# Cross-attention with a gate, one core: last value store, first value rows and second x asked for elsewhere in the queues, first product by parts, first value tile cast sooner

### Which function is being tuned?

```
qp = x @ Wq + bq;  kp = ctx @ Wk + bk;  vp = ctx @ Wv + bv
w = softmax(qp @ kp.T / sqrt(512));  a = w @ vp
gate = concat(qp, a) @ Wg + bg
out = (a * mask) * sigmoid(gate) + x
```

### Which lines change?

- **SyncE.** In the last round the loads of `v_ext` of batch 0 come ahead of the last v store; x of batch 1 is gone from this queue; both last vg stores come ahead of `v_ext` of batch 1.
- **ScalarE.** Its queue issues the four DMAs of x of batch 1, in round k = 9, after the cast of vT and ahead of that of v. It waits for `xT_lo` before them.
- **First product g.** By parts: for each chunk the high-by-high matmuls of all four banks, then high by low, then low by high, each set with a wait of its own. The filling matmuls are 10, not 12.
- **ctxT.** Both engines halve all of ctxT before wqg, and the first mt product waits for ctxT chunk by chunk.
- **First value tile.** ScalarE casts its high part before the last mt evacuation, GpSimd subtracts before the wg2 halves.

```
 for k in range(KT):                              # SyncE
-    store_v(k)
     if k == KT - 1:
         sync.wait_ge(job_done, J["v", KT - 1] + 1)
         wait_stored(2)
         load_vext(0)
-        sync.wait_ge(xT_lo, C)
-        load_xT(1)
+    store_v(k)
     if k >= 1:
         store_vg(k - 1)
...
+store_vg(KT - 1)
 load_vext(1)
-store_vg(KT - 1)

-for _ in range(12):                              # TensorE
+for _ in range(10):
     pe.matmul(turn_ps[:, :], zeros[:, 0:P], zeros[:, :], start=True, stop=True)
 for c in range(C):
-    pe.wait_ge(qk_lo, 2 * c + 2)
-    for cc in range(C):
-        last = products(bank[bank_of(J["g", cc])][:, :], ..., (c,))
+    for n, (s, m) in enumerate(PRODUCTS):
+        if n == 0:
+            pe.wait_ge(qk_hi, 2 * c + 2)
+        else:
+            pe.wait_ge(qk_lo, 2 * c + n)
+        for cc in range(C):
+            last = pe.matmul(bank[bank_of(J["g", cc])][:, :], wkT[:, s, c, cc * P:(cc + 1) * P], wqT[:, m, c, :],
+                             start=(c == 0 and n == 0), stop=(c == C - 1 and n == 2))
...
-pe.wait_ge(ctxT_lo, C)
 for m in range(MB * C):
...
+    for c in range(C):
+        if m == 0:
+            pe.wait_ge(ctxT_lo, c + 1)
+        last = products(ps[:, 0:MCOLS], ..., (c,))

 for c in range(C):                               # ScalarE; DVE likewise
     act.wait_ge(ctxT_in[c], 16)
     hi(ctxT[:, HI, c], ctxT_raw[:, c], ctxT_hi)
+for c in range(C):
     job_hi_of(("wqg", c), wqg[:, HI, c], bank[bank_of(J["wqg", c])][:, :])
...
 for m in range(MB * C):
     k = m % C
+    if m == MB * C - 1:
+        v_hi_of(0)
     act.wait_ge(job_done, J["mt", m] + 1)
...
 for k in range(KT + 1):
     if k >= 2:
         vT_hi_of(k - 1)
-    if k < KT:
-        (cast of v of tile k)
+    if k == KT - 1:
+        act.wait_ge(xT_lo, C)
+        for c in range(C):
+            act.dma_start(x_raw[:, c], io["xT"][1, :, c]).then_inc(xT_in[c], 16)
+    if 1 <= k < KT:
+        v_hi_of(k)

+v_lo_of(0)                                       # GpSimd
 for c in range(1, C, 2):
     pool.wait_ge(wg2_hi, c + 1)
     lo(wg2[:, LO, c], wg2_raw[:, c], wg2[:, HI, c], wg2_lo[1])
 for k in range(KT + 1):
-    if k < KT:
-        (low part of v of tile k)
+    if 1 <= k < KT:
+        v_lo_of(k)
```

More of the change, by code:

```diff
@@ L337, in _ @@
             pe.wait_ge(zeros_made, 1)
-            for _ in range(12):
+            for _ in range(10):
                 pe.matmul(turn_ps[:, :], zeros[:, 0:P], zeros[:, :], start=True, stop=True)
             for c in range(C):
-                pe.wait_ge(qk_lo, 2 * c + 2)
-                for cc in range(C):
[L343 to L346, removed]
+                for n, (s, m) in enumerate(PRODUCTS):
[6 more added lines that the diff above has]
+                                         start=(c == 0 and n == 0), stop=(c == C - 1 and n == 2))
+                        if c == C - 1 and n == 2:
+                            last.then_inc(job_done, 1)
             for k in range(C):
@@ L368, in _ @@
                     pe.wait_ge(job_drained, J["g", C - 1] + 1)
-                products(ps[:, 0:MCOLS], lambda s, c: g_s[:, s, c, k * P:(k + 1) * P],
-                         lambda s, c: ctxT[:, s, c, mcols(m)]).then_inc(job_done, 1)
+                for c in range(C):
+                    if m == 0:
+                        pe.wait_ge(ctxT_lo, c + 1)
+                    last = products(ps[:, 0:MCOLS], lambda s, c: g_s[:, s, c, k * P:(k + 1) * P],
+                                    lambda s, c: ctxT[:, s, c, mcols(m)], (c,))
+                last.then_inc(job_done, 1)
             def turn_v(k):
@@ L506, in _, with v_hi_of @@
                 hi(ctxT[:, HI, c], ctxT_raw[:, c], ctxT_hi)
+            for c in range(C):
                 job_hi_of(("wqg", c), wqg[:, HI, c], bank[bank_of(J["wqg", c])][:, :])
             act.wait_ge(dots_made, DOT["wqbk", C - 1] + 1)
+            def v_hi_of(k):
+                n = KROWS[k]
+                act.wait_ge(job_drained, J["v", k] + 1)
+                if k >= 2:
+                    act.wait_ge(v_stored[k % 2], 16 * (k // 2))
+                hi(v_st[k % 2][0:n, HI, 0:D], v_f[0:n, :], v_hi)
             for m in range(MB * C):
                 k = m % C
+                if m == MB * C - 1:
+                    v_hi_of(0)
                 act.wait_ge(job_done, J["mt", m] + 1)
@@ L777, in _, with v_lo_of @@
                 lo(wv[:, LO, c], wv_raw[:, c], wv[:, HI, c], wv_lo)
+            def v_lo_of(k):
+                n = KROWS[k]
+                pool.wait_ge(v_hi, k + 1)
+                lo(v_st[k % 2][0:n, LO, 0:D], v_f[0:n, :], v_st[k % 2][0:n, HI, 0:D], v_lo)
+            v_lo_of(0)
             for c in range(1, C, 2):
@@ L781, in _ @@
             for k in range(KT + 1):
-                if k < KT:
-                    n = KROWS[k]
-                    pool.wait_ge(v_hi, k + 1)
-                    lo(v_st[k % 2][0:n, LO, 0:D], v_f[0:n, :], v_st[k % 2][0:n, HI, 0:D], v_lo)
+                if 1 <= k < KT:
+                    v_lo_of(k)
                 if k in (7, 8):
```

### What did one profiled run look like?

The page is one execution under the profiler, slowest core; times in us unless marked ns, Lnnn a source line. Parts: engine busy times, 40 slices in busy tenths (PEclk is TensorE's granted clock), DMA queues, the critical chain, the costliest instruction groups (busy, mean ns, idle before and its releaser), DMA issues.

```text
span 427.9 us, 5238 instructions
## 1 busy us (share of the span) xinstructions
PE 413.0 (97%) x1876; PEld 328.7 (77%) x1876; DVE 228.9 (53%) x404; ACT 144.9 (34%) x251; POOL 123.9 (29%) x96
## 2 busy tenths in 40 slices
PE   8999998999997699999999999999999999999996
PEld 4879986888775487877878778787777878778784
DVE  4686556555560465464555636465464554736453
ACT  5554242234222142332414424142332414424121
POOL 0004115445824050522505134050532505134000
PEclk9999998999999799999999999999999999999999
DMA  8975433368599467759586785958759586685412
GB/s 276 392 271 222 142 86 147 149 215 281 197 254 286 151 209 260 205 206 283 192 264 196 226 241 205 283 191 251 197 215 291 187 256 201 222 245 201 164 51 98
DMA packets 42934, 92.11 MB, mean 215 GB/s; under 512 B 4780, under 2 KB 4780, under 8 KB 42268
## 3 DMA queue, kind: packets, MB, share of 16 engines
q1 hardware_dynamic: 42332, 90.72, 64.7%
q10 hardware_dynamic: 576, 1.05, 0.7%
HBM read 64.75 MB, written 27.00 MB: 214 GB/s over the span
## 4 chain that ended last, share of the span: by engine, by line
PE 84%; DMA 4%; SPq 3%; POOL 2%; ACT 2%; DVE 2%; issue 2%; ACTq 0%; DVEq 0%
PE bank L424 40%; PE bank L325 27%; PE bank L454 3%; PE bank L455 3%; PE bank L448 3%; PE bank L447 3%; DMA v_dram<-v_st 3%; PE bank L436 2%; POOL v_st L764 1%; DMA wqT_raw<-in_wqT 1%; PE bank L395 1%; POOL wg L764 1%; POOL xT L764 1%; SPq L271 1%; PE bank L377 1%
## 5 line engine op out<-in xcount | busy, mean ns | idle before, releaser
L424 PE MATMUL bank<-wqg,xT 128*128 128x512 f32 x768 | 194.3, 399 | 0.0
L424 PEld LDWEIGHTS bank<-wqg,xT 128*128 128x128 f32 x768 | 143.7, 190 | 31.0
L764 POOL TENSOR_TENSOR xT<-x_raw,xT 128x512 fp32r<-128x512 f32 x64 | 87.1, 1388 | 187.8 <-ACT xT L487 187.8
L727 DVE SCALAR_TENSOR_TENSOR prod_sb<-tanh_sb,bank 128x512 f32<-128x512 f32 x64 | 43.9, 686 | 82.9 <-ACT tanh_sb L571 82.9
L571 ACT ACTIVATE tanh_sb<-bank 128x512 f32<-128x512 f32 x64 | 38.2, 598 | 127.6 <-PE bank L448 119.4
L738 DVE SCALAR_TENSOR_TENSOR out_sb<-prod_sb,half_mask,x_rows 128x512 f32<-128x512 f32 x64 | 54.5, 851 | 1.7
L325 PE MATMUL bank<-xT,mt 128*77 128x512 f32 x192 | 47.1, 394 | 1.7 <-POOL xT L764 1.7
L325 PEld LDWEIGHTS bank<-xT,mt 128*77 128x77 f32 x192 | 27.8, 146 | 17.7 <-POOL xT L764 2.1
L487 ACT ACTIVATE xT<-x_raw 128x512 fp32r<-128x512 f32 x64 | 35.3, 622 | 4.0 <-DMA x_raw<-in_xT 4.0
L325 PE MATMUL bank<-wv,ctxT 128*128 128x512 f32 (+1 forms) x120 | 31.8, 416 | 0.0
L325 PE MATMUL bank<-wg,vT 128*128 128x512 f32 (+1 forms) x120 | 29.6, 393 | 0.0
(11 more groups left out here) (73 smaller groups left out, 362.9 us busy)
## 6 DMA issues: line engine op xcount, KB each, us to landing
x_raw<-in_xT SPq DMA_DIRECT2D x64, 256.0 KB, 10.1
x_rows<-in_x SPq DMA_DIRECT2D x32, 512.0 KB, 5.4
out_y<-out_sb SPq DMA_DIRECT2D x64, 256.0 KB, 3.8
v_ext<-v_dram SPq DMA_DIRECT2D x32, 308.0 KB
v_dram<-v_st SPq DMA_DIRECT2D x18, 512.0 KB, 3.2
v_ext<-v_dram SPq DMA_DIRECT2D x16, 180.0 KB
ctxT_raw<-in_ctxT SPq DMA_DIRECT2D x4, 624.0 KB, 10.5
ctx_rows<-in_ctx SPq DMA_DIRECT2D x4, 616.0 KB
```

The lines of the kernel that those rows point to most:

```text
L424: pe.matmul(gate_ps[n % 3][:, :], xT[b % 2][:, s, c, q], wqg[:, m, c, :], start=(c == 0 and (s, m) == PRODUCTS[0]), stop=False)
L727: dve.scalar_tensor_tensor(prod_sb[:, n % 2, :], tanh_sb[:, n % 2, :], 1.0, attn_ps[n % 2][:, :], ALU.add, ALU.mult).then_inc(prod_made, 1)
L764: pool.tensor_tensor(dst, src, f32(hi_), ALU.subtract).then_inc(made, 1)
```

### How fast was the old version?

| | us |
|---|---|
| Median of 3 runs | 429.19 (427.93 to 429.38) |
| Profiled execution, its own time | 429.65 |
| Its span | 427.9 |
| TensorE busy (matmuls) | 413.0, 97% of the span |
| TensorE weight loads | 328.7 |
| DVE busy | 228.9 |
| ScalarE busy | 144.9 |
| GpSimd busy | 123.9 |
| Mean granted TensorE clock | 0.987 of full |

### What was expected?

TensorE, busy 97% of the span, was taken as the bound, so only its waits and half-clock stretches could be won. Terms 0.45 + 0.60 + 1.2 + 1.7 + 8.0 = 12.0 off 429.65 gave 417.7 us, range 414.8 to 421.6.

### Did it help?

Change in run time: -2.8%.

| | us |
|---|---|
| Median before, run beside it | 428.81 (427.93 to 429.38, 4 runs) |
| Median with the change | 416.81 (416.75 to 416.89, 4 runs) |
| Ratio | 0.9722, 95% interval 0.9703 to 0.9741 |
| Profiled execution, its own time, and its span | 416.89, 415.1 |
| Mean granted TensorE clock | 1.0 of full (0.987 before) |

The change gives 2.8%, 12.0 us (11.1 to 11.5 against the medians of the kernel before beside the later kernels). The forecast was 417.7, in a range from 414.8 to 421.6. First the page of the changed kernel: busy times, and the chain that ended last by engine.

The account below looks back on a forecast made before the run.

Parts of the forecast that it names:

- wait of 1 to 3 us for `v_ext`: Sign of a right forecast: TensorE would wait once, 1 to 3 us, for the first `v_ext` in batch 0.
- First product, -0.45: Program start: the first wkT product starts 0.81 us sooner, half of it lost to the slow clock; -0.45 us.
- ctxT ahead of wqg, -0.60: Before mt: casting all ctxT ahead of wqg removes TensorE's wait for ctxT's last low quarter; -0.60 us.
- First value tile, -1.2 and -1.7: Near 66 us: earlier casts cut TensorE's wait from 1.6 to 0.4, -1.2 us; no clock fall behind it, -1.7 us.
- Start of batch 0, 4.0 sooner: Batch 0's first gate product at 119.4 instead of 123.36, 4.0 us sooner through the early parts.
- ScalarE's issues, nothing: End of value phase: four x issues on ScalarE cost 2.0 us within 2.4 slack, so they stay hidden.
- Batch 0, -8.0: Batch 0 takes 20.5 us instead of 28.54, mostly by ending waits for the last store and x; -8.0 us.
- The wait of 1.8 for `v_ext`: Batch 0: with x asked first, TensorE waits 1.8 us for the first `v_ext` instead of 1.1.
- x's 4.0 us ahead of `v_ext`: Batch 0 loads: of the 4.0 us for x, some 2.2 would still delay the first `v_ext`.
- The last store: Batch 0: it lands at 135.4 in the old times, due at 138.0, so TensorE no longer waits 3.8 us.
- The share of 6 us for the second `v_ext`: DMA queue: of 8.4 us from x whole to last store landed, 6 put on the second `v_ext`; bounds 4.2, 8.4.
- no wait: Rival: x is served while the DMA engines are free, so `v_ext` costs TensorE no wait; 415.9 us, chance 0.14.

Follow-up runs that it names:

- vT ahead: The changed kernel with only ScalarE's cast of vT of tile 1 moved ahead of that of vg of tile 0; 415.77 us.
- one cast ahead: The changed kernel with vT of tile 1 cast before vg of tile 0, and batch 1's first x cast before the probabilities' high parts; 416.08 us.
- tile late: The changed kernel with only the first value tile's casts put back behind the wg2 halves on ScalarE and GpSimd; 417.74 us.
- the four profiles named: Changed kernel with first value tile, first product or ctxT order put back, or vT and one x cast moved ahead; 417.74, 417.06, 416.73, 416.08 us.
- even pieces: The kernel before with only each `v_ext` load cut into eight DMAs of 64, 13, 64, 13, 16, 3, 32 and 45 rows; 421.27 us.
- tail alone: The changed kernel with first product, ctxT order and first value tile put back, the chunk-wise ctxT wait kept; 418.94 us.
- store ahead: The kernel before with only the last vg store moved ahead of the second `v_ext` on SyncE; 421.53 us.

### Why was the prediction right, and where its terms were not?

The forecast was 0.9 from the median, and the mechanism of its largest term is shown: the last store moved ahead, moved back, or freed of uneven pieces moves the first tanh, and the time with it. Of the signs named, two failed: there was no wait of 1 to 3 us for `v_ext`, and batch 1 started at 139.01, not 139.9. Several terms were off, and the total is close because they partly cancel.

- *First product, -0.45.* Measured 0.25 in the medians. In the profiled execution it was 7.07 - 6.22 = 0.85, at full speed: 48 products from 6.22 took 11.18, so the clock did not wait for the old moment. With vT ahead the start came 0.29 sooner still, at 5.93, and the 48 took 11.47, so that was lost again. The bound on the other side happened in two profiles, of one cast ahead and of tile late: the 48 took 12.79 and 13.11, 1.6 and 1.9 more. Both kernels have 10 filling products; none of the five profiles with 12 shows it, against two of the nine with 10, which is too few to lay it on the filling.
- *ctxT ahead of wqg, -0.60.* The wait went, but not by the order to which the term gave it. The chunk-wise wait, which the sum had not priced, does it alone.
- *First value tile, -1.2 and -1.7.* The wait fell from 1.6 to 0.3, as worked out. The clock term was mis-sized. It is what one profiled execution lost, and others with the same wait don't have the fall. And where it goes, TensorE meets the wait of 0.3 for the low half of vT, which ScalarE casts behind vg and which the fall had hidden: so even in that execution its absence gives 0.97, not 1.7. Undoing the whole step costs 0.9 in the medians. vT ahead shows what its wait is worth.
- *Start of batch 0, 4.0 sooner.* 119.4 was forecast, 119.35 came, in the profiled executions. It is partly luck: 0.4 more from the first product, 0.7 less behind the value tile (from 67.95 to 76.09 before, from 64.92 to 72.09 now, 0.97 gained and not 1.7), and 0.4 more at ctxT and at the value tile together. In the medians the early parts give 2.7 (2.1 and the 0.6 for ctxT).
- *ScalarE's issues, nothing.* Right: four took 1.78, with nothing waiting behind them.
- *Batch 0, -8.0.* The profiled executions give 8.9, the medians some 8.4 for the whole tail. The wait of 1.8 for `v_ext` was mis-sized: it is nil in the changed kernel, and 0.3 to 0.6 in the four profiles named. Of x's 4.0 us ahead of `v_ext` the prediction counted 2.2; those four show 0.6 to 0.8 (13.0 to 13.3 less 12.45). Behind it the 0.8 for x came in, since attend no longer held TensorE back: GpSimd took 5.48 for four subtractions, 1.37 each, not 1.28. 18.30 + 0.35 + 0.8 is 19.45; it was 19.66.
- *The last store.* 135.4 in the old frame, so 131.4 in the new; it was there by 127.88, 3.5 sooner. Of this 1.5 is a slip: 1.8 is x's lead over the new `v_ext`, but the first of these loads goes out at 115.04 instead of 118.36, 3.3 sooner. The share of 6 us for the second `v_ext` lies between what two pairs of runs show: 13.8 less 9.0, 4.8, in the old order, and 13.3 less 5.3 to 6.9, so 6.4 to 8.0, in the new. With 2.6 us to spare it didn't matter.

Of the rivals, "no wait" (415.9) came nearest to what batch 0 did, with x's 0.8 in the place of the wait. The rule by which a second issuing queue saves only issue time (the Trainium skill, "DMA: Bandwidth & Descriptors", section "Issuing engines are not separate DMA queues") gave 419.5 here through a late `v_ext`; that wait did not come. The rule itself isn't contradicted: it has the transfers interleave, and that x asked first is served whole before `v_ext` was the prediction's own step. The kernel with x back on SyncE is 1.2 us slower, by a way that no run isolates.

### What carries over to other kernels?

When something waits for *all* stores to land, put the last store ahead of prefetches that nobody wants yet, and look at the DMA engine that ends last, not at the mean: here 16 engines busy to 0.06 while everything waits were the sign, and cutting 77 rows into 64 and 13, and 19 into 16 and 3, was worth 6.6 us in the old order. Such gains overlap: the store's order was worth 6.8 us alone and 4.7 as the last step. And before a low clock goes into a sum, see whether other executions have it; one profile is one draw.

### What did the hardware show?

- GpSimd can hold up a DVE product of two SBUF tensors for several of its instructions. The product takes 0.23 us alone, 1.32 in the changed kernel, where it meets one GpSimd subtraction, and 6.22 where five follow one another without a gap. The Trainium skill ("SBUF — State Buffer", section "SBUF: two separate sides") has the shared port pair locked for one whole instruction by whoever starts first. The 1.32 agrees; the 6.22 goes beyond it, as DVE did not get in between GpSimd's instructions.
- The same wait of 1.59 us has slow products behind it (12 in 4.5 to 4.6 us instead of 3.0) in some executions (before, tile late, even pieces) and none in others (tail alone, store ahead).
- At the start of the program the 48 products took 11.2 us in most profiles, 11.5 in one and 12.8 or 13.1 in two. The granted clock reads 1.00 for those stretches in all of them, as it does from 1 to 5 us, where the filling products take 0.44 us each, so this column does not show that slowness; the mean duration of a product does.
